# A graph layer on one core: GpSimd's first gather of each tile waits until the preceding tile's rows have landed

**Profile.** How to read it: one execution, slowest core, us unless ns; L and a number is a source line. 1 busy time by engine, 2 the same in 40 slices (tenths; PEclk the granted TensorE clock), 3 DMA queues, 4 the chain that set the end, 5 groups by cost and what they waited for, 6 DMA issues and landing times. The chain is left out here.

```text
span 1528.5 us, 27997 instructions
## 1 busy us (share of the span) xinstructions
PE 1058.0 (69%) x6567; PEld 833.0 (54%) x6567; DVE 1065.9 (70%) x2778; ACT 553.7 (36%) x1295; POOL 967.0 (63%) x872
## 2 busy tenths in 40 slices
PE   1599476735477777777777777776777767777751
PEld 1477354523355665655655655655655656656641
DVE  8888456745767767766766766766866766867457
ACT  3244253300244344334334334434334434434530
POOL 5000077787777777777777777777777777772000
PEclk9999888856699899999899999999999999989975
DMA  9455675545455555555555555555555555552005
GB/s 280 147 190 189 121 195 156 158 113 133 127 146 138 134 142 136 134 144 137 130 143 138 136 139 137 136 138 138 140 136 138 138 135 140 139 134 69 25 1 168
DMA packets 165939, 210.71 MB, mean 138 GB/s; under 512 B 51115, under 2 KB 130539, under 8 KB 165791
## 3 DMA queue, kind: packets, MB, share of 16 engines
q0 software_dynamic: 39936, 110.81, 28.7%
q1 hardware_dynamic: 125959, 99.41, 23.1%
HBM read 165.80 MB, written 44.30 MB: 137 GB/s over the span
## 5 line engine op out<-in xcount | busy, mean ns | idle before, releaser
L652 POOL DMA_INDIRECT ring<-feat_d,idx x832 | 941.4, 1132 | 265.3 <-issue 255.9
L1514 PE MATMUL bank<-ring,hot 128*64 128x265 f32 x1664 | 217.4, 403 | 53.3 <-DVE ring L1149 52.9
L1149 DVE TENSOR_TENSOR ring<-ring 128x1024 f32<-128x1024 f32 x208 | 240.2, 1217 | 5.6 <-issue 5.6
L1494 PE MATMUL bank<-w_s,hT 128*128 128x256 f32 x784 | 220.1, 443 | 3.9 <-ACT hT L1381 3.9
L1543 PEld LDWEIGHTS bank<-late,w_s 128*128 128x128 f32 x1568 | 206.1, 212 | 10.0 <-ACT late L1374 6.8
L1543 PE MATMUL bank<-late,w_s 128*128 128x128 f32 x1568 | 205.8, 296 | 5.8 <-ACT late L1374 5.8
L1103 DVE COPY idx<-srcT 128x16 int32 (+1 forms) x50 | 14.8, 296 | 277.3 <-DMA ring<-feat_d,idx 277.3
L1494 PEld LDWEIGHTS bank<-w_s,hT 128*128 128x128 f32 x784 | 175.1, 230 | 35.9 <-ACT hT L1381 4.5
L1514 PEld LDWEIGHTS bank<-ring,hot 128*64 128x64 f32 x1664 | 120.1, 140 | 112.8 <-issue 50.4
L1473 PE MATMUL bank<-ident,lk 128*16 128x128 f32 x208 | 39.0, 322 | 151.2 <-DVE lk L1112 151.2
L1381 ACT ACTIVATE hT<-bank,b_s 128x128 f32<-128x128 f32 x392 | 110.9, 371 | 65.9 <-PE bank L1543 65.8
(11 more groups left out here) (229 smaller groups left out, 1816.6 us busy)
## 6 DMA issues: line engine op xcount, KB each, us to landing
parts_d<-wout SPq DMA_DIRECT2D x208, 66.2 KB
lists<-dloc_d SPq DMA_DIRECT2D x104, 128.0 KB
ring<-feat_d,idx POOLq DMA_INDIRECT x832
parts_d<-hot SPq DMA_DIRECT2D x50, 265.0 KB, 2.8
parts<-parts_d SPq DMA_DIRECT2D x49, 265.0 KB
xs<-in_x SPq DMA_DIRECT2D x74, 128.0 KB, 2.9
feat_d<-parts SPq DMA_DIRECT2D x49, 130.0 KB, 2.7
big<-in_x SPq DMA_DIRECT2D x7, 896.0 KB, 11.1
```

Source lines behind the costliest of these rows:

```text
L652: pool.indirect_dma_start(out=ring[:, u * TI + q, 0:AW], out_offset=None, in_=feat_d, in_offset=bass.IndirectOffsetOnAxis(ap=idx[:, u, q:q ...
L1149: V.tensor_tensor(feats, feats, rows[:, :, C:C + HEADS].unsqueeze(3) .to_broadcast([P, TG, HEADS, HD]), ALU.mult).then_inc(S("scaled"), 1)
L1494: mm = T.matmul(bk_o[:, 0:C], hT[:, m, :], w2_s[:, m, :], start=(m == 0), stop=(m == FT - 1))
L1514: mm = T.matmul(bank[2 + n][c * WIN:(c + 1) * WIN, 0:SW], hot[:, q, :], ring[:, u * TI + q, 0:SW], start=(j == 0), stop=(j == TG - 1))
```

**Starting point.**

| what | value |
|---|---|
| time of the profiled execution | 1530.32 us |
| its span | 1528.5 us |
| VectorE (DVE) busy | 1065.9 us, 70% |
| TensorE (PE) busy | 1058.0 us, 69% |
| GpSimd (POOL) busy | 967.0 us, 63% |
| ScalarE (ACT) busy | 553.7 us, 36% |
| gathers' queue (q0) | 110.81 MB, 28.7% of 16 engines' span |

**Task.**

```python
N, E, DIN, H, DOUT = (6250, 100000, 256, 4, 64)   # 106250 edges with the loops
h = (x @ W).reshape(-1, H, DOUT)
a_src = jnp.einsum('nhd,hd->nh', h, att_src)
a_dst = jnp.einsum('nhd,hd->nh', h, att_dst)
e = jax.nn.leaky_relu(a_src[src] + a_dst[dst], NEG_SLOPE)
m = jax.ops.segment_max(e, dst, num_segments=N)
...
ex = jnp.exp(e - m[dst])
s = jax.ops.segment_sum(ex, dst, num_segments=N)
alpha = ex / jnp.where(s[dst] > 0, s[dst], 1.0)
msgs = alpha[:, :, None] * h[src]
out = jax.ops.segment_sum(msgs, dst, num_segments=N)
...
x = x + _L0_gnn_ref(xn, ...) + _L0_mix_ref(xn[None], ...)[0]
x = x + _L0_ffn_ref(_layernorm(x, axis=-1)[None], ...)[0]
```

**Patch.** Ahead of the first gather of a tile, GpSimd also waits for the semaphore of the last group of gathers of the tile before (the other half of the ring). The other waits, the gathers and their order stay as they are.

```diff
                 def fill(k, u):
                     for g in range(GI):
-                        made, used = number(pool, k + 1), None
+                        made, used, landed = number(pool, k + 1), None, None
                         if not known_below(k, 2):
                             used = number(pool, NB * (k - 2) + g // 2 + 1)
+                        if g == 0 and not known_below(k, 1):
+                            landed = (f"rows_in{1 - u}{GI - 1}", number(pool, 32 * (k - 1 - (1 - u)) + 64))
                         pool.wait_ge(S("idx_made"), 2)
                         if g == 0:
                             pool.wait_ge(S("idx_made"), made)
+                        if landed is not None:
+                            pool.wait_ge(S(landed[0]), landed[1])
                         if used is not None:
                             pool.wait_ge(S("sums_done"), used)
                         gather(pool, u, g)
```

**Predicted.** GpSimd's gathers were taken to bound the kernel: 51 stops of 1.9 to 2.3 us, 97 to 119 us, some 108 us, on 1530 us, less a few microseconds in the first tiles, gave 1636 us, range 1612 to 1660 us.

**After the run.** Change in run time: +9.6%.

With the wait the kernel takes 1677.5 us (median of 8 runs, 1673.3 to 1680.1) against 1530.1 us of the kernel before beside it (8 runs): a ratio of 1.0964, 95% interval 1.0951 to 1.0976. It is slower by 147.4 us; the forecast was 1636 us, 1612 to 1660 us.

A forecast was written before the change was run, and what follows sets the result against it.

The forecast's parts named there:

- the gathers set the pace: Long middle part: GpSimd's 832 gathers, mean 1.13 us, are the path; sixteen with gaps fill a tile's 22.5 us.
- the landing takes 2.2 to 2.6 us behind the last gather: Tile boundary and run's end: VectorE sees the rows 2.2 and 2.6 us after the last gather ends.
- less the gap of 0.3 us that is there anyway: Between two tiles: each stop costs 2.2 to 2.6 us less the existing 0.3 us gap, 1.9 to 2.3 us.
- a few microseconds off for the first tiles: First tiles: a wait for the sums of two tiles back may hide part of the cost, a few microseconds.
- The way to the other side: First gather already held by the sums wait, or fewer long gathers: time stays 1530 us; chance 0.03 within 0.2%.

**Why the prediction was right in its mechanism and wrong in its size.**

**The main cause.** The kernel is slower by 147 us because GpSimd, whose gathers follow each other without a break and set the pace, now stops 51 times. Its idle time ahead of the gathers rose from 265.3 to 414.5 us, 2.93 us a stop; that is the whole of the 148.1 us by which the profiled spans differ. With the same wait placed four gathers later, where the rows have already landed, the kernel took 1529.6 us against 1529.3 us of the kernel before: the wait costs only where GpSimd stands still. A stop consists of the landing, 2.33 us (118.8 us in 51 waits, measured with a memset of GpSimd between the wait and the gather), and a restart of 0.9 us until the next gather starts (0.10 us in the memset's place and 0.79 us behind it), less the 0.30 us that lie between two gathers anyway: 2.33 + 0.10 + 0.79 - 0.30 = 2.92 us, and 51 of them make 149 us.

**That the gathers set the pace** was right. Nothing later gave the time back: VectorE's wait for rows grew by 149.9 us, as much as GpSimd's idle time, and the gathers' own busy time stayed (941.4 and 939.2 us).

**That the landing takes 2.2 to 2.6 us behind the last gather** was right: with 2.93 us more per stop, and GpSimd's gather 0.81 us behind VectorE's start, the landing as VectorE sees it is 2.93 + 0.30 - 0.81 = 2.42 us. That the middle of the range fits so well has some luck in it. Over all tiles VectorE's start came 2.09 us (median) behind a tile's last gather before the change and 2.41 us after it; the forecast's 2.4 us came from one such boundary, 2.2 us, and the last gather of the kernel, 2.6 us. What makes the landing longer no run shows. The Trainium skill, page "DMA: Bandwidth & Descriptors", section "Anatomy of one DMA — SWDGE (gpsimd) path", puts a fixed cost of about 2.0 us on a transfer issued by GpSimd, most of it the wait until the last byte is confirmed. The trace agrees roughly if the time is counted from the end of GpSimd's instruction, 2.33 us to its waking; from the start of that instruction it is 0.95 us more. The Trainium skill, same page, section "Rules for kernel authors", advises to issue a transfer early and to wait for it late; the run with the wait four gathers later, at 1529.6 us, is such a case.

**The step that failed: a stop costs the landing "less the gap of 0.3 us that is there anyway", 1.9 to 2.3 us.** A stop cost 2.93 us. The forecast took the landing as the end of the stop and left the restart out of the sum. In truth VectorE goes on 0.81 us before GpSimd's next gather does, though both wait for the same rows. 51 x 0.81 = 41 us, and 1636 + 41 = 1677 us, the measured time. That this comes out to the microsecond is luck in part: the forecast had taken a few microseconds off for the first tiles, and there the stops were the longest (5.29, 3.45, 4.44 and 3.90 us). The 0.81 us are not a late wake: a memset behind the wait starts 0.11 us before VectorE's copy. They are not the waits in between: with the memset right ahead of the gather 0.79 us remain. And they are hidden as long as GpSimd doesn't stop: with the memset but without the wait for the rows, the gather follows the memset after 0.19 us and the kernel took 1528.5 us against 1526.8 us. What happens in the 0.8 us, whether the gather waits there or already works ahead of its recorded start, no run shows.

**The price could have been read before.** Once its gathers had begun, GpSimd stopped for longer than a microsecond only once in the kernel before, for the sums of the first tile. The timeline has that stop:

```profile
218.87 0.34 DVE L1103 COPY idx<-srcT 128x16 int32<-128x16 int32 x1
...
235.05 2.01 PE L1514 MATMUL bank<-ring,hot 128*64 128x265 f32 x16 [1.53 <-DVE ring L1149]
237.10 0.39 ACT L1351 ACTIVATE wout<-bank 128x265 f32<-128x265 f32 x1 [4.38 <-PE bank L1514]
...
238.07 0.94 POOL L652 DMA_INDIRECT ring<-feat_d,idx  x1 [2.35 <-DVE idx L1103]
```

ScalarE and GpSimd wait there for the same sums, which end at 237.06. (The index copy that the row names is again not the cause: this gather opens the third tile and needs the copy made behind the first tile's rows, at 218.87.) ScalarE starts at 237.10, the gather 0.97 us later. That one row would have told of a restart of nearly a microsecond.

**The way to the other side** was that in the kernel before the wait for the sums of two tiles back already holds the first gather, or that a drained queue lets fewer gathers run long. Neither came: the gap ahead of a tile's first gather was 0.30 us in nearly every tile before, and the gathers' busy time hardly changed (941.4 to 939.2 us).

**The slower clock is not a cause.** The mean granted clock of TensorE fell from 0.892 to 0.858 of full speed, while its busy share fell from 69% to 65%; but GpSimd's idle time alone makes up the difference, and VectorE went on waiting for rows, not for TensorE.

**What to carry to other kernels.**

Where a queue of gathers runs back to back and sets the pace, as here, count for a stop in it the landing of the last gather and a restart, not the landing alone; look for the one place where the queue already stops, and read the restart from when another engine wakes on the same event. The wait by itself cost nothing that could be measured (1529.6 against 1529.3 us): put it where what it waits for has already come, here a few gathers later. And be careful with the cause that a list of waits names: two engines that wake on one event look as if one had released the other, and only a run that really waits for that engine tells them apart.

**What the runs showed that was not expected.**

- A gather starts 0.79 us behind the instruction that ends a stop (a memset), but 0.19 us behind the same instruction in a running queue (0.30 us between two gathers). A memset of 0.12 us in that gap of each tile cost nothing clear of noise (1528.5 against 1526.8 us).
- GpSimd wakes on a DMA's semaphore as fast as VectorE: its memset started 0.11 us before VectorE's copy in one run, 0.02 us before it in another.
- The long gathers are tied to VectorE's work. A tile's sixth gather ends 0.22 us after VectorE's pair of two-input comparisons wherever the two meet, whether it started 0.38 us ahead of the pair or 0.07 us behind its start. With the first gather released by VectorE's copy, 0.35 us later, the sixth gathers fell from 1.76 to 1.41 us on the mean, and GpSimd's busy time by 18.7 us; that run, with one stop fewer, took 1668.8 us against 1677.5 us. The Trainium skill, page "SBUF — State Buffer", section "SBUF: two separate sides", says that VectorE and GpSimd share a pair of ports under an exclusive lock, and that a VectorE instruction with two inputs in SBUF contends for it only against a GpSimd instruction that reads SBUF; the one that starts first keeps the pair for its whole instruction. That the gather, which takes its indices from SBUF, ends just behind the pair agrees with such a lock; that it is held even where its recorded start comes first does not follow from it. No run here took the comparisons away.
